# Moving the low part of the next head's key weights on VectorE behind the two parts of the key features

## The chip, the cores and the metric

The kernel runs on one core of one Trainium2 chip. The metric is the device time of one execution in microseconds (us); the median of the runs is compared. One execution was also recorded by the hardware profiler, and all rows below come from that one.

## The reference, cut to what matters

The program is a two-layer graph network on 625 nodes of 256 features. The part that matters here is the feature-map attention of the second layer (`_L1_mix_ref`), eight heads of 256 features each, with the other axis of the input being the 625 nodes:

```python
k = (inputs @ Wk[:, h] + bk[h]) * scale            # likewise q and v
phi(x) = exp(x @ proj.T - 0.5 * sum(x * x)) * (1 / sqrt(M)) + EPS_ATT
phi_q, phi_k = phi(q), phi(k)
kv = phi_k.T @ v                                   # 256 x 256 for each head
z  = phi_q @ sum_over_nodes(phi_k)
attn = (phi_q @ kv) / z
attn_out = sum over heads of attn @ Wo[h]  (+ bo)
```

In the graph convolution of the same layer the neighbours are summed with a normalised adjacency matrix; that matrix is prepared beside the first five heads.

## The kernel before, in words

**Precision.** Every matrix product of the heads is made in three passes. An operand is split into a high part (rounded, tile name ending in `_hi`) and a low part (the rest, `_lo`); the passes are high by high, low left by high right, high left by low right (`PASSES`, and the helper `product`, whose matmuls all carry line 139). A low part is one subtraction, the helper `rest`, whose instruction carries line 118 wherever it is called.

**The heads.** `run_heads` has one program for each engine. Each is a loop over the heads with the same body, `head(h)`, and the engines are kept in step by semaphores. The first five heads are one loop with the adjacency steps, two more are a loop without them, the last stands alone. Heads are counted from 0 here. In the rows the raw and split key and query weights are `first_head_raw`, `g_w_hi` and `g_w_lo` (the key weights, WK, share a buffer with other layers, and so do the query weights, WQ), the exponentials of the key features are `g_xn` (called `exp_k` in `run_heads`), and their two parts are `heads_phi_k_hi` (line 1670) and `heads_phi_k_lo` (line 1672). Nodes are in 5 tiles of 125.

**TensorE in a head**, in order: the half squared norms of the keys (`g_aux`, line 1846); the key features before the exponential (`g_rt<-..heads_kT..`); the query features, first half, closed by line 1830; then the product of values' input with the key features, `pxT`, in two blocks of 15 matmuls, each block high by high, low inputs by high features, high inputs by low features (it waits for `pk_ready`, counts 1 and 2 of the head); the query features, second half; the small `g_aux` matmuls of line 1870, which wait for `px_lo`; the products with Wv and Wo; the next head's keys and queries in between; the output.

**ScalarE in a head**: the high part of the next key weights; five exponentials (line 1783, then `uk_exp`); first half of the query features' exponential; the high part of the next query weights; in the first five heads the high part of one adjacency tile (line 1790, waits for `adj_ready`); the high part of `pxT` (line 1792, then `px_hi`); and more.

**VectorE in a head** before the change: the low part of the next head's key weights (`weights_low(h + 1, WK)`, line 1668's call); the wait for `uk_exp`; high and low part of the key features; the shift of the next value weights (line 1005); the low part of the next query weights; in the first five heads the adjacency tile (line 1661, then `adj_ready`); the wait for `px_hi` and the low part of `pxT` (line 1679, then `px_lo`); and the rest of the head. Engines take their own instructions in program order.

**SyncE** reloads the raw weights: it waits for `w_lo` of a matrix and then fetches that matrix for the head after, in the order WK, WQ, WV, WO.

Of the kernel before, what the change touches and what calls it, by code (L numbers as in the profile page):

```python
# [54 lines left out]
WQ, WK, WV, WO = range(4)  # L55
# [53 lines left out]
def halves(ap):  # L109

    return ap.rearrange("p (c n) -> p c n", c=2)
# [1414 lines left out]
def run_heads(nc, inp, g):  # L1526
# [10 lines left out]
    with ExitStack() as ctx:  # L1537
# [66 lines left out]
        @block.vector  # L1604
        def _(dve):
            own = Own(dve, vec)
            def sum_squares(h, what):

                dve.wait_ge(squared, h * 4 + (2 * what + 2))
                sq, to = (k_sq, k_sum) if what == 0 else (q_sq, q_sum)  # L1610
                nc.vector.tensor_tensor(to[:], sq[:, 0], sq[:, 1], ALU.add).then_inc(summed, 1)  # L1611
                if what:
                    dve.wait_ge(summed, h * 2 + 2)
                    nc.vector.tensor_tensor(q_half[:], q_sum[0:HALF], q_sum[HALF:P], ALU.add).then_inc(q_sum_ready, 1)  # L1614
                    dve.wait_ge(q_sum_ready, h * 3 + 1)
                    nc.vector.tensor_copy(q_sum_split[0:HALF], q_half[:]).then_inc(q_sum_ready, 1)
                    dve.wait_ge(q_sum_ready, h * 3 + 2)
                    nc.vector.tensor_tensor(q_sum_split[HALF:P], q_half[:], q_sum_split[0:HALF].bitcast(F32), ALU.subtract).then_inc(q_sum_ready, 1)

            def key_bias(h):  # L1620
                dve.wait_ge(aux_done, h * 2 + 1)
                nc.vector.tensor_copy(sqk[:], aux[0:R, 0:T]).then_inc(sqk_ready, 1)

            def first_qk_low(what, f):
                dve.wait_ge(fm_free, 2 * what + f + 1)
                parts, whole = ((kT_parts, kT), (qT_parts, qT))[what]
                rest(nc.vector, parts, whole, (slice(None), f)).then_inc(qk_lo, 1)

            first_qk_low(0, 0)
            first_qk_low(0, 1)  # L1630
            sum_squares(0, 0)
            own.settle()
            own.add(nc.vector.tensor_copy(feature0[:], g.xn[:, :, 0:1]))
            own.add(nc.vector.memset(g.xn_parts[0][:, :, 0:1].bitcast(F32), 1.0))
            own.add(nc.vector.memset(g.xn_parts[1][:, :, 0:1].bitcast(F32), 0.0))
            own.settle()
            key_bias(0)
            first_qk_low(1, 0)
            first_qk_low(1, 1)
            sum_squares(0, 1)  # L1640

            def weights_low(h, m):
                dve.wait_ge(w_hi[m], h + 1)
                rest(nc.vector, wgt[m], raw[m]).then_inc(w_lo[m], 1)

            def low_part(h, what, f):

                dve.wait_ge(fm_free, h * 6 + (2 * what + f + 1))
                parts, whole = ((kT_parts, kT), (qT_parts, qT))[what]
                rest(nc.vector, parts, whole, (slice(None), f)).then_inc(qk_lo, 1)  # L1650

            def adjacency_low(t):

                dve.wait_ge(adj_hi, t + 1)
                rest(nc.vector, g.adj, g.edges, (slice(None), bass.ds(t, 1))).then_inc(adj_lo, 1)

            def adjacency(t):

                dve.wait_ge(dinv_in, 16)
                tile = g.edges[:, bass.ds(t, 1)]  # L1660
                nc.vector.scalar_tensor_tensor(tile, tile, g.deg[:, bass.ds(t, 1)], dinv_row[:].unsqueeze(1), ALU.mult, ALU.mult).then_inc(adj_ready, 1)

            def neighbours_low(f):
                dve.wait_ge(agg_hi, KB - f)
                nc.vector.tensor_tensor(halves(g.xT_parts[1][:, f]), fm[f][:, :, 0:CH], halves(g.xT_parts[0][:, f].bitcast(F32)), ALU.subtract)

            def head(h, last=False, with_adjacency=False):
                weights_low(h + 1, WK)
                dve.wait_ge(uk_exp, h + 1)
                nc.vector.tensor_single_scalar(phi_k[0][:], exp_k[:], EPS, ALU.add).then_inc(pk_ready, 1)  # L1670
                dve.wait_ge(pk_ready, h * 2 + 1)
                nc.vector.scalar_tensor_tensor(phi_k[1][:], exp_k[:], EPS, phi_k[0][:].bitcast(F32), ALU.add, ALU.subtract).then_inc(pk_ready, 1)  # L1672
                if not last:
                    shift_head_values(dve, nc.vector, g, h + 1)
                weights_low(h + 1, WQ)
                if with_adjacency:
                    adjacency(h)
                dve.wait_ge(px_hi, h + 1)
                nc.vector.tensor_tensor(pxT[1][:].rearrange("p k m -> p (k m)"), rt[0][:],
                                        pxT[0][:].rearrange("p k m -> p (k m)").bitcast(F32), ALU.subtract).then_inc(px_lo, 1)  # L1680
                if with_adjacency:
                    adjacency_low(h)

                dve.wait_ge(aux_done, h * 2 + 2)
                z = aux[:, Z0:Z0 + 2 * KB].rearrange("p (k a) -> p k a", k=KB)[:, :, 0]
                nc.vector.tensor_copy(kvo[0][:, :, D], z).then_inc(z_ready, 1)
                dve.wait_ge(z_ready, h + 1)
                nc.vector.tensor_tensor(kvo[1][:, :, D], z, kvo[0][:, :, D].bitcast(F32), ALU.subtract)
                if last:
                    own.add(nc.vector.tensor_copy(g.xn_parts[0][:, :, 0:1], feature0[:]))  # L1690
                    own.settle()
                    rest(nc.vector, g.xn_parts, feature0, (slice(None), slice(None), slice(0, 1))).then_inc(restored, 1)

                dve.wait_ge(fm_free, h * 6 + (UQ + 2))
                nc.vector.tensor_single_scalar(phi_q[0][:], exp_q[:], EPS, ALU.add).then_inc(pq_ready, 1)
                dve.wait_ge(kvt_done, h + 1)
                whole = rt[1][:].rearrange("p (k m) -> p k m", k=KB)
                nc.vector.tensor_copy(kvT[0][:], whole).then_inc(kvt_hi, 1)
                dve.wait_ge(kvt_hi, h + 1)
                rest(nc.vector, kvT, whole).then_inc(kvt_lo, 1)  # L1700
                dve.wait_ge(pq_ready, h * 2 + 1)
                nc.vector.scalar_tensor_tensor(phi_q[1][:], exp_q[:], EPS, phi_q[0][:].bitcast(F32), ALU.add, ALU.subtract).then_inc(pq_ready, 1)
                if not last:
                    weights_low(h + 1, WV)
                    low_part(h + 1, 0, 0)
                dve.wait_ge(kvo_done, h + 1)
                nc.vector.tensor_copy(kvo[0][:, :, 0:D], rt[2][:].rearrange("p (k m) -> p k m", k=KB)).then_inc(kvo_hi, 1)
                dve.wait_ge(kvo_hi, h + 1)
                nc.vector.tensor_tensor(kvo[1][:, :, 0:D], rt[2][:].rearrange("p (k m) -> p k m", k=KB),
                                        kvo[0][:, :, 0:D].bitcast(F32), ALU.subtract).then_inc(kvo_lo, 1)  # L1710
                if not last:
                    low_part(h + 1, 0, 1)
                    sum_squares(h + 1, 0)
                else:
                    for f in (1, 0):
                        neighbours_low(f)
                for t in range(T):
                    dve.wait_ge(out_done, h * T + (t + 1))
                    bank = rt[OUT_BANK[t]]
                    nc.vector.reciprocal(rec[:, t:t + 1], bank[0:R, D:D + 1]).then_inc(rec_ready, 1)  # L1720
                    dve.wait_ge(rec_ready, h * T + (t + 1))
                    dve.wait_ge(out_free, h * T + (t + 1))
                    nc.vector.scalar_tensor_tensor(g.att[:, t], bank[0:R, 0:D], rec[:, t:t + 1], g.att[:, t], ALU.mult, ALU.add).then_inc(out_free, 1)  # L1723
                if not last:
                    weights_low(h + 1, WO)
                    low_part(h + 1, 1, 0)
                    key_bias(h + 1)
                    sum_squares(h + 1, 1)
                    low_part(h + 1, 1, 1)

            with dve.Fori(0, T) as h:
                head(h, with_adjacency=True)
            with dve.Fori(T, H - 1) as h:
                head(h)
            head(H - 1, last=True)

        @block.scalar
# [605 lines left out]
```

## Time and profile before

| what | value |
|---|---|
| median of 3 runs | 678.16 us (677.79 to 678.4) |
| profiled execution, its own time | 678.88 us |
| span of its trace | 677.1 us |
| TensorE busy (matmul / weight load) | 657.6 us, 97% / 634.3 us |
| VectorE, ScalarE, GpSimd busy | 501.6, 389.2, 111.6 us |
| mean granted clock of TensorE | 0.992 of full speed |

The span is what the trace covers; 1.8 us of the execution lie around it. Busy time of an engine is an average over stages. Instructions of VectorE and ScalarE that follow one another without a wait overlap a little in the records, so that the distance between two starts, not the recorded duration, is what one of them takes from its engine's time.

### The profile page before, as it was taken

The page shows a single profiled execution, that of the slowest core. Times are in us where ns is not written, and L with a number is a line of the kernel's source. Part 1 is how long each engine was busy: PE and PEld are TensorE (multiplying, and loading weights), DVE is VectorE, ACT ScalarE, POOL GpSimd, SP SyncE. Part 2 cuts the span into 40 slices and gives each one's busy share as a digit, 9 for nine tenths or more (in the row PEclk, how much of TensorE's full clock was granted, in tenths as well). Part 3 has the DMA queues.
Part 4 walks back from the last instruction along what each step waited for, and adds up shares of the span by engine and source line. Part 5 has one row for each costly group of instructions (what it writes and reads, how often), then busy time and mean ns, then how long its engine had stood idle before and what let it go on. Part 6 is the DMA issues. An engine that isn't in the chain of part 4 may idle for free.

```text
span 677.1 us, 12839 instructions
## 1 busy us (share of the span) xinstructions
PE 657.6 (97%) x4754; PEld 634.3 (94%) x4754; DVE 501.6 (74%) x1048; ACT 389.2 (57%) x662; POOL 111.6 (16%) x130
## 2 busy tenths in 40 slices
PE   8999999999999999899999999999999999999996
PEld 8999999899899998899999999999989789988996
DVE  7899999998566555788888888787746523748563
ACT  7867776998465655556647546555313242365551
POOL 1004022003153354200000000000003042123320
PEclk9999999999899998999999999999999999999998
DMA  4100002000352200211111111110027000042101
GB/s 134 29 1 1 2 1 75 1 1 1 95 191 76 61 18 1 71 32 42 51 46 39 54 46 39 45 42 30 1 68 218 10 9 1 0 129 61 45 1 39
DMA packets 32268, 30.66 MB, mean 45 GB/s; under 512 B 5058, under 2 KB 30329, under 8 KB 32228
## 3 DMA queue, kind: packets, MB, share of 16 engines
q1 hardware_dynamic: 32227, 30.13, 14.5%
q8 instruction: 25, 0.41, 0.3%
q14 instruction: 16, 0.12, 0.1%
HBM read 29.47 MB, written 0.65 MB: 44 GB/s over the span
## 4 chain that ended last, share of the span: by engine, by line
PE 46%; DVE 10%; issue 9%; POOL 4%; ACT 3%; DMA 1%; DVEq 0%; POOLq 0%; ACTq 0%
PE g_fm L139 16%; PE g_rt L139 11%; PE g_fm L1423 5%; PE g_rt L2204 4%; PE g_rt L1438 3%; PE g_fm L2179 3%; DVE heads_phi_k_lo L1672 2%; POOL ffn_w_lo L118 2%; POOL g_w_lo L118 2%; PE g_aux L1846 1%; DVE heads_q_sum L1611 1%; DVE heads_q_half L1614 1%; DVE heads_phi_k_hi L1670 1%; DVE heads_qT_lo L118 1%; DMA ffn_raw<-in_L_ffn_W 1%
## 5 line engine op out<-in xcount | busy, mean ns | idle before, releaser
L779 PE MATMUL g_fm<-count_src_space,count_dst_space 125*125 125x313 bf16 x640 | 108.4, 298 | 0.2 <-DVE count_src_space L488 0.2
L118 DVE TENSOR_TENSOR ffn_hid_lo<-ffn_hid,ffn_hid_hi 128x628 fp32r<-128x628 f32 x56 | 51.1, 915 | 55.6 <-ACT ffn_hid L1351 55.6
L779 PEld LDWEIGHTS g_fm<-count_src_space,count_dst_space 125*125 125x125 bf16 x640 | 86.3, 137 | 1.6 <-DVE count_src_space L488 0.8
L485 DVE TENSOR_SCALAR count_dst_space<-count_node_no,count_dst_f 125x626 bf16<-125x626 f16 x160 | 54.5, 378 | 0.1
L779 PE MATMUL g_rt<-count_src_space,count_dst_space 125*125 125x313 bf16 x160 | 47.7, 298 | 0.0
L1351 ACT ACTIVATE ffn_hid_hi<-g_fm,g_affine 128x628 fp32r<-128x628 f32 x32 | 28.0, 875 | 30.5 <-PE g_fm L1423 26.8
L664 ACT ACTIVATE count_src_space<-count_away,count_field,count_neg_field 125x314 bf16<-125x314 f16 x70 | 39.2, 638 | 0.0
L1989 POOL MEMSET g_edges<- 128x6 f32 x1 | 0.1, 105 | 225.6 <-DVE layer_att L1723 225.6
L118 POOL TENSOR_TENSOR ffn_w_lo<-ffn_raw,ffn_w_hi 128x512 fp32r<-128x512 f32 x19 | 26.4, 1392 | 51.9 <-DVE ffn_w_hi L1180 51.9
L656 ACT ACTIVATE count_away<-count_node_no,count_neg_column 125x314 f16<-125x314 f16 x70 | 32.9, 550 | 0.3
L488 DVE TENSOR_SCALAR count_src_space<-count_node_no,count_column,count_field 125x314 bf16<-125x314 f16 x90 | 32.3, 359 | 0.0
L1351 ACT ACTIVATE ffn_hid_hi<-g_fm,first_par_col 128x628 fp32r<-128x628 f32 x24 | 18.9, 786 | 21.1 <-PE g_fm L1423 20.5
L139 PE MATMUL g_fm<-g_xT_hi,g_w_hi 128*128 128x314 f32 x144 | 28.4, 312 | 1.2 <-ACT heads_kT L1764 0.7
L139 PE MATMUL g_fm<-g_xT_lo,g_w_hi 128*128 128x314 f32 x144 | 27.8, 308 | 0.6 <-DVE g_xT_lo L278 0.6
L139 PE MATMUL g_fm<-g_xT_hi,g_w_lo 128*128 128x314 f32 x144 | 27.9, 309 | 0.0
L1351 ACT ACTIVATE ffn_hid<-g_fm,g_affine 128x628 f32<-128x628 f32 x32 | 27.8, 868 | 0.0
L118 POOL TENSOR_TENSOR g_w_lo<-first_w,g_w_hi 128x512 fp32r<-128x512 f32 x15 | 20.0, 1342 | 35.2 <-DVE g_w_hi L1180 35.2
L1753 ACT ACTIVATE heads_q_sq<-g_fm,first_head_hb_col 128x628 f32<-128x628 f32 x14 | 11.0, 787 | 24.4 <-PE g_fm L139 24.4
L1771 ACT ACTIVATE g_xT<-g_fm 128x628 f32<-128x628 f32 x16 | 11.1, 696 | 23.8 <-PE g_fm L1830 23.8
L1264 DVE SCALAR_TENSOR_TENSOR g_x<-g_rt,ffn_gate,g_x 125x256 f32<-125x256 f32 x60 | 24.5, 474 | 0.0
L139 PEld LDWEIGHTS g_fm<-g_xT_hi,g_w_hi 128*128 128x128 f32 x144 | 22.0, 189 | 2.0 <-ACT heads_kT L1764 1.0
L139 PEld LDWEIGHTS g_fm<-g_xT_lo,g_w_hi 128*128 128x128 f32 x144 | 22.7, 189 | 1.1 <-DVE g_xT_lo L278 1.1
(451 smaller groups left out, 1914.1 us busy)
## 6 DMA issues: line engine op xcount, KB each, us to landing
first_w<-in_L_ffn_expert_w SPq DMA_DIRECT2D x9, 256.0 KB, 4.7
ffn_raw<-in_L_ffn_expert_w SPq DMA_DIRECT2D x9, 256.0 KB, 2.7
first_w<-in_L_ffn_W SPq DMA_DIRECT2D x8, 256.0 KB, 3.2
ffn_raw<-in_L_ffn_W SPq DMA_DIRECT2D x8, 256.0 KB, 3.7
first_head_raw<-in_L_mix_Wk SPq DMA_DIRECT2D x8, 256.0 KB, 2.7
first_head_raw<-in_L_mix_Wq SPq DMA_DIRECT2D x8, 256.0 KB, 2.8
first_head_raw<-in_L_mix_Wv SPq DMA_DIRECT2D x8, 256.0 KB
first_head_raw<-in_L_mix_Wo SPq DMA_DIRECT2D x8, 256.0 KB, 2.6
```

The costliest lines, as they stand in the source:

```text
L118: return engine.tensor_tensor(lo[at], whole[at], hi[at].bitcast(F32), ALU.subtract)
L139: mm = nc.tensor.matmul(to, left(i, k), right(j, k)[:, at], start=n == 0 and k == 0, stop=n == 2 and k == blocks - 1 and not more)
L485: ins = nc.vector.tensor_scalar(hot_dst[:, i, :], node_no[:], dst_f[:, c:c + 1], None, ALU.is_equal)
L488: ins = nc.vector.tensor_scalar(hot_src[:, i, :], node_no[:, 0:LO + 1], column[:, c:c + 1], field[:, c:c + 1], ALU.is_equal, ALU.mult)
L656: nc.scalar.activation(away[:, n], node_no[:, 0:LO + 1], ACT.Abs, bias=neg_column[:, c:c + 1]).then_inc(away_ready, 1)
L664: nc.scalar.activation(hot_src[:, i, :], away[:, n], ACT.Relu, bias=field[:, c:c + 1], scale=neg_field[:, c:c + 1]).then_inc(src_hot, 1)
L779: mm = nc.tensor.matmul(cnt[t][0:R, 0:LO], hot_dst[:, i, t * R:(t + 1) * R], hot_src[:, i, 0:LO], start=first, stop=last)
L1264: ins = nc.vector.scalar_tensor_tensor(g.x1[:, t], rt[b][0:R, at:at + D], gate[:, t, bass.ds(e, 1)], g.x1[:, t], ALU.mult, ALU.add)
L1351: nc.scalar.activation(halves(to[:, k]), fm[k][:, :, 0:CH], ACT.Relu, bias=bias, scale=scale).then_inc(done, 1)
L1423: mm = nc.tensor.matmul(fm[f][:, c, 0:CH], w[s][m][i][:, k, f * P:(f + 1) * P], src[j][:, k, c * CH:(c + 1) * CH], start=n == 0 and k == 0 ...
L1438: mm = nc.tensor.matmul(rt[b][0:R, at:at + D], hid_parts[1][j][:, k, t * R:(t + 1) * R], w[s][2][i][:, k], start=n == 0 and k == 0, stop=n ...
L2204: mm = nc.tensor.matmul(rt[v % 3][0:R, 0:cols], src[i][:, k, t * R:(t + 1) * R], w[j][:, k], start=k == 0 and n == 0, stop=k == blocks - 1 ...
```

## The change

On VectorE, in every head, the subtraction that makes the low part of the next head's key weights is issued behind the two instructions that make the high and the low part of the key features. Nothing is added or removed, and no semaphore count changes. `w_lo` of the key weights is raised later in the head.

```diff
             def head(h, last=False, with_adjacency=False):
-                weights_low(h + 1, WK)
                 dve.wait_ge(uk_exp, h + 1)
                 nc.vector.tensor_single_scalar(phi_k[0][:], exp_k[:], EPS, ALU.add).then_inc(pk_ready, 1)
                 dve.wait_ge(pk_ready, h * 2 + 1)
                 nc.vector.scalar_tensor_tensor(phi_k[1][:], exp_k[:], EPS, phi_k[0][:].bitcast(F32), ALU.add, ALU.subtract).then_inc(pk_ready, 1)
+                weights_low(h + 1, WK)
                 if not last:
                     shift_head_values(dve, nc.vector, g, h + 1)
                 weights_low(h + 1, WQ)
```

## Rows read from the trace of the kernel before

**Rows 1.** Busy time by stretch: us, PE, PEld, DVE, ACT, POOL, clock, DMA, GB/s

```profile
310.00:500.00 190.00, 189.58 (x1463) 187.78 (x1462) 151.99 (x263) 101.74 (x172) 0.00 (x0) 1.00 0.12 37
500.00:560.00 60.00, 59.42 (x340) 52.66 (x340) 29.70 (x53) 18.47 (x27) 15.40 (x14) 1.00 0.29 86
560.00:677.00 117.00, 108.84 (x756) 104.53 (x755) 68.86 (x149) 50.35 (x77) 27.93 (x30) 0.98 0.13 40
```

**Rows 2.** Waits of the weight loads in the heads: us in total, times, longest

```profile
PEld g_rt L139 <- DVE heads_phi_k_lo L1672: 2.1, 8, 0.3
PEld g_rt L139 <- DVE heads_phi_k_hi L1670: 0.9, 1, 0.9
```

**Rows 3.** Chain that ended last, in order of time, head 4: start, us, what

```profile
398.82 0.27 DVE g_w_lo L118
399.09 0.25 issue
```

**Rows 4.** Timeline of VectorE, head 4: start, us, instruction, idle before in brackets

```profile
398.74 0.69 DVE L118 TENSOR_TENSOR g_w_lo<-first_head_raw,g_w_hi 128x512 fp32r<-128x512 f32 x1
399.34 0.82 DVE L1670 TENSOR_SCALAR heads_phi_k_hi<-g_xn 125x1280 fp32r<-125x1280 f32 x1
400.19 1.49 DVE L1672 SCALAR_TENSOR_TENSOR heads_phi_k_lo<-g_xn,heads_phi_k_hi 125x1280 fp32r<-125x1280 f32 x1
401.60 0.68 DVE L1005 TENSOR_TENSOR first_head_raw<-first_head_raw,first_head_wv_first 128x512 f32<-128x512 f32 x1
...
402.80 0.87 DVE L1661 SCALAR_TENSOR_TENSOR g_edges<-g_edges,g_deg,first_head_dinv_row 125x628 f32 x1
405.04 0.69 DVE L1679 TENSOR_TENSOR heads_pxT_lo<-g_rt,heads_pxT_hi 128x512 fp32r<-128x512 f32 x1 [1.38 <-ACT heads_pxT_hi L1792]
```

**Rows 5.** Timeline of ScalarE, head 4

```profile
397.79 1.21 ACT L1783 ACTIVATE g_xn<-g_rt,heads_sqk 125x256 f32<-125x256 f32 x3 [0.43 <-PE g_rt L139]
...
403.81 0.72 ACT L1790 CAST layer_adj_hi<-g_edges  x1 [2.07 <-DVE g_edges L1661]
404.43 0.58 ACT L1792 CAST heads_pxT_hi<-g_rt 128x512 fp32r<-128x512 f32 x1
```

**Rows 6.** Timeline of the weight loads of TensorE, head 4

```profile
400.21 0.68 PEld L139 LDWEIGHTS g_rt<-heads_phi_k_hi,layer_xn_hi 125*128 125x128 f32 x5
400.82 0.66 PEld L139 LDWEIGHTS g_rt<-heads_phi_k_hi,layer_xn_lo 125*128 125x128 f32 x5
401.74 0.66 PEld L139 LDWEIGHTS g_rt<-heads_phi_k_lo,layer_xn_hi 125*128 125x128 f32 x5 [0.26 <-DVE heads_phi_k_lo L1672]
402.32 0.67 PEld L139 LDWEIGHTS g_rt<-heads_phi_k_hi,layer_xn_hi 125*128 125x128 f32 x5
...
406.11 0.19 PEld L1870 LDWEIGHTS g_aux<-heads_pick_first,heads_pxT_hi 128*128 128x128 f32 x1
```

**Rows 7.** Timelines of head 0: ScalarE, VectorE, matmuls and weight loads

```profile
290.27 2.02 ACT L1783 ACTIVATE g_xn<-g_rt,heads_sqk 125x256 f32<-125x256 f32 x5
...
292.94 0.69 DVE L118 TENSOR_TENSOR g_w_lo<-first_head_raw,g_w_hi 128x512 fp32r<-128x512 f32 x1
...
294.42 0.86 PE L139 MATMUL g_rt<-heads_phi_k_hi,layer_xn_hi 125*128 125x256 f32 x5 [0.63 <-DVE heads_phi_k_hi L1670]
...
299.25 0.69 DVE L1679 TENSOR_TENSOR heads_pxT_lo<-g_rt,heads_pxT_hi 128x512 fp32r<-128x512 f32 x1 [1.37 <-ACT heads_pxT_hi L1792]
...
300.29 0.19 PEld L1870 LDWEIGHTS g_aux<-heads_pick_first,heads_pxT_hi 128*128 128x128 f32 x1
```

**Rows 8.** Timelines of head 5, without adjacency: ScalarE and weight loads

```profile
430.86 0.59 ACT L1792 CAST heads_pxT_hi<-g_rt 128x512 fp32r<-128x512 f32 x1 [2.64 <-PE g_rt L139]
...
432.55 0.19 PEld L1870 LDWEIGHTS g_aux<-heads_pick_first,heads_pxT_hi 128*128 128x128 f32 x1
```

**Rows 9.** Timelines: SyncE's fetch of the key weights, ScalarE's next use

```profile
399.59 0.38 SPq L994 DMA_DIRECT2D first_head_raw<-in_L_mix_Wk  x1
...
422.47 0.62 ACT L1745 CAST g_w_hi<-first_head_raw 128x512 fp32r<-128x512 f32 x1
```

## The prediction, made before the changed kernel was run

> **What bounds the kernel now.** I read the busy time by stretch first. Across the heads TensorE is busy for 189.58 of 190 us at full clock, and behind them it stays the fullest engine, 59.42 of 60 and 108.84 of 117 us [rows 1]. So an edit on VectorE can only win what TensorE still waits for, and it costs nothing until it makes TensorE wait somewhere else. The list of waits names what is left: in the heads the weight loads waited 8 times, once in each head, for the low part of the key features, 2.1 us in all, and once, in head 0, 0.9 us for the high part [rows 2]. The moved instruction stands right in front of these two parts. The chain of waits confirms that the path runs through it in a middle head [rows 3]. Then I read one head engine by engine (head 4; heads 1 to 3 repeat it, shifted by some 26.45 us a head) [rows 4 to 6], then head 0 and a head without adjacency [rows 7, 8].
>
> How long is one stall worth? Weight loads of a group of five follow each other by 0.61 us (400.21 to 400.82). The load for the low features should so have started at 401.43, and started at 401.74; the group behind it came 0.58 later, near the usual distance [rows 6]. So TensorE loses 0.31 us there in each of heads 1 to 7, a little more than the idle time that the view prints (0.26), because loads normally run ahead.
>
> **Step 1: how much earlier the key features come, heads 1 to 7.** The moved subtraction takes a slot of 0.60 us: it starts at 398.74 and the high features at 399.34 [rows 4]. Without it VectorE is free at 398.74, but the high features also wait for the last exponential, and ScalarE ends that at 397.79 + 1.21 = 399.00 [rows 5]. The nearest row for the step from ScalarE's end to VectorE's start is the high part of pxT: 404.43 + 0.58 = 405.01, and the low part starts at 405.04 [rows 4, 5]; so 0.03 us. New start 399.03, that is 0.31 earlier, not 0.60: half of the slot is lost to a new wait for ScalarE. What is queued behind that wait on VectorE is the low features, the moved subtraction and all that follows. The low features still start 0.85 behind the high ones and take 1.49, so they end at 401.37 in place of 401.68. The old distance from that end to the load is 401.74 - 401.68 = 0.06; new load 401.43, just where it would stand unstalled. The stall goes, with nothing or up to 0.05 us left of it: 0.31 us won at this place, between 0.26 and 0.31.
>
> The Trainium skill (Perfetto Trace Analysis, Per-instruction lifecycle) says that an instruction of VectorE begins to fetch its data only once its semaphores are met, ahead of the start that the profile reports, so a released instruction has a part that a queued one hides. As an estimate with 58 cycles at 0.96 GHz from VectorE: DVE Perf Modes (the section on the TRN2 errata), that is 0.06 us, which would leave 0.25 in place of 0.31 for each head and 0.2 us less in all. The row above has 0.03 between the two engines, and the sum goes by it.
>
> **Step 2: what the later subtraction pushes back.** Everything that VectorE does behind the features until its next wait starts later. The shift of the value weights stood at 401.60, 2.26 behind the high features [rows 4]. New: 399.03 + 2.26 + 0.60 = 401.89, later by 0.29. In heads 1 to 4 the adjacency tile of line 1661 moves with it, 402.80 to 403.09; ScalarE's line 1790 waits for that tile (403.81), and pxT's high part stands behind it in ScalarE's order, 0.62 later (404.43) [rows 4, 5]. So pxT's high part moves to 404.72 although TensorE has its product 0.31 earlier, and pxT's low part ends at 405.73 + 0.29 = 406.02. The load of line 1870 waits for it: with 0.05 to 0.06 for the release it starts at 406.07 or 406.08, where the gain of step 1 would have put it at 406.11 - 0.31 = 405.80 [rows 6]. So the next stall gives back 0.27 of the 0.31. What is left is 0.04, up to 0.10 because the first load no longer has the 0.1 to 0.15 us of running ahead; I take 0.06 for each of the four heads, 0.25 in all, with bounds 0.0 and 0.4.
>
> **Step 3: head 0.** There the exponentials end at 290.27 + 2.02 = 292.29, before VectorE reaches the place at 292.94, so the whole slot of 0.60 is won for the high features, and TensorE, which stood idle for 0.63 in front of them and is free at 293.79, follows by 0.60 (294.42 to 293.82) [rows 7]. But the shift and the adjacency tile then stand where they stood, so pxT's low part still ends at 299.25 + 0.69 = 299.94 and line 1870 loads at 300.00 at the earliest, against 300.29 before [rows 7]. Head 0 brings 0.30, bounds 0.2 and 0.35.
>
> **Step 4: heads 5, 6 and 7.** They have no adjacency step. pxT's high part waits for TensorE itself (idle 2.64 before it, released by PE) [rows 8], and so moves forward with TensorE. Its low part ended 0.03 + 0.69 behind 431.45, at 432.17, before the load at 432.55; both move together. Nothing is given back: 3 x 0.31 = 0.93, bounds 0.75 and 0.96.
>
> **What costs nothing, and its cover.** The low key weights come 2.5 us later in the head; TensorE needs them for the next head's keys only some 6 us behind. SyncE waits for them before it fetches the next key weights (399.59), and the fetches of WQ, WV and WO are queued behind that; the fetch moves to about 402.15, and ScalarE reads what it brings at 422.47 [rows 9], so 20 us of room become 17.5. The query weights' fetch, in line behind it, moves by some 0.3 us. If one of these covers were gone, the load would be on the path; I see nothing that uses it up.
>
> **Sum.** 0.30 + 0.25 + 0.93 = 1.48, rounded to 1.45 us for the small rest in step 1. The profiled execution took 678.88 (span 677.1 and 1.8 around it); it would take 677.4. It lies 0.7 above the median of the runs; the difference is the same against either, so 678.16 - 1.45 = 676.7 us. Behind the heads all work follows TensorE or what it releases, so that I carry the gain through whole; a small loss there is in the range.
>
> **The rivals.**
> (a) The full gain: pxT is not late, and every head wins its stall. 0.60 for head 0 and 7 x 0.31 = 2.77, 675.4 us. For it speaks that 2.1 and 0.9 us are what the waits list [rows 2]. Against it: line 1790 waits for line 1661 in order, in five of the heads [rows 5]. Chance 0.07.
> (b) The high features do not come earlier in heads 1 to 7, and the change ends slower. The chain prints 0.25 of "issue" ahead of them, from 399.09 on [rows 3]; if that is a latency of the high features behind ScalarE's end at 399.00 and not the rest of the slot, they stay at 399.34. Then nothing is won in heads 5 to 7, and in heads 1 to 4 the adjacency tile is late by a whole slot, 0.60: pxT's low part ends at 406.33, line 1870 loads at 406.38 in place of 406.11, and each head loses 0.27, 1.1 in all; head 0 still wins 0.30. Time 678.16 + 0.8 = 679.0. The point from which a middle head loses: a start of the high features later than 0.26 us before the old one. Against it: the distance is 0.60 also in head 0, where the exponential had ended 0.65 earlier than VectorE was there (292.29 against 292.94 [rows 7]), so 0.60 is the slot. Chance 0.08.
> (c) The gain is there and part of it is lost: the stall of step 1 keeps 0.1 us, or the stages behind the heads hold an absolute time (a fetch, or the clock, which is at 0.98 in the last stretch [rows 1]). Some 0.8 us, 677.4. Chance 0.2.
> (d) It does nothing that can be measured because VectorE's order is not what sets the features: excluded by the rows of head 4, so within (b).
>
> **How the numbers follow.** My forecast, 676.7, has 0.65. Its own range is 676.4 to 677.0 by the bounds (0.95 to 1.7, rounded out by the scatter of the runs, which span 0.6 us). 0.2% of the time is 1.36 us, about what a measurement of this kernel can tell from no change; the forecast stands just beyond it, so with scatter it falls beyond in some three of four cases less the low half of its bounds: 0.46 of the 0.65. With (a) 0.07, faster is 0.53. (c), most of (b), and the rest of the forecast make 0.43 for within 0.2%. Slower by over 0.2%: 0.04, from (b) with a longer latency. The range that should hold in 8 of 10: 676.0 to 678.0; it takes in (c) and leaves out (a) and (b).
>
> **What would show it.** In the trace of the changed kernel: the high features of head 4 start some 0.3 us earlier against the exponential before them, directly behind it, and 0.60 earlier in head 0. The list of waits of the weight loads has no more 0.3 us for the low features in heads 1 to 7. In its place line 1870 waits for pxT's low part, about 0.25 us, in heads 0 to 4 and not in heads 5 to 7. The distance from head to head falls by 0.3 us where there is no adjacency and by less than 0.1 where there is. I would be wrong if VectorE needs much more than 0.03 us to start behind ScalarE, if the adjacency tile is not what pxT waits for, or if a stall at line 1870 costs more than its start tells.

## The result, and the profile after

The changed kernel takes 675.36 us (median of 6 runs, 674.19 to 677.05) against 678.22 us before (6 runs, 677.79 to 678.61): ratio 0.9956, 95% interval 0.9945 to 0.9968. It is 2.9 us faster where 1.45 were forecast, and it lies under the stated range. Its profiled execution took 674.19 us, span 672.5.

The first view is again the busy time by stretch (columns as in [rows 1]), for two of the stretches shown of before and three short ones.

```profile
310.00:500.00 190.00, 189.79 (x1463) 187.98 (x1462) 152.47 (x263) 100.26 (x169) 0.10 (x1) 1.00 0.12 37
560.00:672.50 112.50, 104.08 (x734) 99.75 (x732) 68.06 (x148) 49.61 (x76) 27.91 (x30) 0.99 0.14 42
...
182.00:185.40 3.40, 3.22 (x21) 2.72 (x20) 2.67 (x7) 2.30 (x3) 1.28 (x1) 1.00 0.93 289
267.30:270.70 3.40, 3.31 (x27) 2.95 (x27) 3.16 (x11) 0.77 (x2) 1.37 (x4) 1.00 0.00 0
663.00:666.40 3.40, 3.40 (x31) 3.40 (x30) 1.74 (x5) 0.00 (x0) 0.00 (x0) 1.00 0.12 30
```

The same view of the kernel before, in stretches that were not read for the prediction:

```profile
182.00:185.40 3.40, 3.40 (x15) 3.40 (x14) 2.69 (x6) 1.35 (x2) 0.41 (x1) 0.50 0.85 257
267.30:270.70 3.40, 3.19 (x16) 3.17 (x16) 3.09 (x9) 0.00 (x0) 0.06 (x1) 0.50 0.00 0
666.70:670.10 3.40, 3.40 (x18) 3.40 (x17) 0.97 (x2) 0.00 (x0) 0.00 (x0) 0.51 0.12 31
```

Here is half of the answer. In the profiled execution of before TensorE's clock was at its lower level (0.50, 1.2 GHz) three times for 3.4 us, twice ahead of the heads and once near the end; in that of the changed kernel it stayed at the upper one in all these places. Both kernels run the same instructions up to VectorE's first moved one, which stands in head 0 (292.94 in the kernel before [rows 7]), so the first two of these places lie ahead of anything that was changed.

Second view, where the heads begin and end: the first weight load of line 1846 in head 0 and the first matmul of line 2204 behind the heads. The kernel before, then the changed one:

```profile
286.83 1.20 PEld L1846 LDWEIGHTS g_aux<-heads_minus,heads_k_sum 128*125 128x125 f32 x10
...
501.92 0.48 PE L2204 MATMUL g_rt<-g_w_hi,g_xT_hi 128*125 128x512 f32 x1 [0.17 <-DVE layer_att L1723]
```

```profile
284.97 1.20 PEld L1846 LDWEIGHTS g_aux<-heads_minus,heads_k_sum 128*125 128x125 f32 x10
...
498.66 0.48 PE L2204 MATMUL g_rt<-g_w_hi,g_xT_hi 128*125 128x512 f32 x1 [0.17 <-DVE layer_att L1723]
```

The heads took 501.92 - 286.83 = 215.09 us and now take 498.66 - 284.97 = 213.69: 1.40 us less, at full clock in both [rows 1]. Of the 4.6 us between the two spans (677.1 and 672.5), 1.86 lie ahead of the heads, where the instructions are the same, and 1.34 behind them.

Third view, the waits of the weight loads in the heads, which answers to [rows 2], and head 4 on VectorE, ScalarE and the weight loads, which answers to [rows 4 to 6]:

```profile
PEld g_aux L1870 <- DVE heads_pxT_lo L1679: 1.2, 5, 0.3
...
PEld g_rt L139 <- DVE heads_phi_k_hi L1669: 0.3, 1, 0.3
PEld g_rt L139 <- DVE heads_phi_k_lo L1671: 0.3, 1, 0.3
```

```profile
395.46 1.20 ACT L1783 ACTIVATE g_xn<-g_rt,heads_sqk 125x256 f32<-125x256 f32 x3 [0.44 <-PE g_rt L139]
...
401.77 0.72 ACT L1790 CAST layer_adj_hi<-g_edges  x1 [2.36 <-DVE g_edges L1661]
402.39 0.58 ACT L1792 CAST heads_pxT_hi<-g_rt 128x512 fp32r<-128x512 f32 x1
```

```profile
396.69 0.83 DVE L1669 TENSOR_SCALAR heads_phi_k_hi<-g_xn 125x1280 fp32r<-125x1280 f32 x1 [0.21 <-ACT g_xn L1783]
397.55 1.49 DVE L1671 SCALAR_TENSOR_TENSOR heads_phi_k_lo<-g_xn,heads_phi_k_hi 125x1280 fp32r<-125x1280 f32 x1
398.96 0.69 DVE L118 TENSOR_TENSOR g_w_lo<-first_head_raw,g_w_hi 128x512 fp32r<-128x512 f32 x1
...
400.77 0.86 DVE L1661 SCALAR_TENSOR_TENSOR g_edges<-g_edges,g_deg,first_head_dinv_row 125x628 f32 x1
403.00 0.69 DVE L1679 TENSOR_TENSOR heads_pxT_lo<-g_rt,heads_pxT_hi 128x512 fp32r<-128x512 f32 x1 [1.37 <-ACT heads_pxT_hi L1792]
```

```profile
398.49 0.66 PEld L139 LDWEIGHTS g_rt<-heads_phi_k_hi,layer_xn_lo 125*128 125x128 f32 x5
399.10 0.65 PEld L139 LDWEIGHTS g_rt<-heads_phi_k_lo,layer_xn_hi 125*128 125x128 f32 x5
...
403.75 0.19 PEld L1870 LDWEIGHTS g_aux<-heads_pick_first,heads_pxT_hi 128*128 128x128 f32 x1 [0.25 <-DVE heads_pxT_lo L1679]
```

The high key features start at 396.69, 0.03 behind the end of the exponentials (395.46 + 1.20), and VectorE is idle for 0.21 in front of them: it waits for ScalarE, as worked out. The load for the low features follows the one ahead of it by 0.61, unstalled. In its place line 1870 waits, 5 times, 1.2 us in all, once in each head with adjacency.

### The profile page after: what moved, and what is told of

Its sections match the earlier page's. It is cut to its first block, busy times and chain, and to the rows that moved or that the text cites. A ratio compares the mean times of both kernels' runs of the same rounds, so it can differ in the third digit from the quotient of the medians.

```text
span 672.5 us, 12839 instructions
## 1 busy us (share of the span) xinstructions
PE 652.2 (97%) x4754; PEld 628.9 (94%) x4754; DVE 501.8 (75%) x1048; ACT 389.3 (58%) x662; POOL 111.8 (17%) x130
## 4 chain that ended last, share of the span: by engine, by line
PE 53%; issue 7%; POOL 4%; DVE 4%; ACT 3%; DMA 1%; SPq 0%; POOLq 0%; DVEq 0%; ACTq 0%
PE g_fm L139 18%; PE g_rt L139 15%; PE g_fm L1423 5%; PE g_rt L2204 4%; PE g_rt L1438 3%; PE g_fm L2179 3%; POOL g_w_lo L118 2%; POOL ffn_w_lo L118 1%; PE g_aux L1846 1%; DMA ffn_raw<-in_L_ffn_Wo 1%; PE g_rt L1495 1%; PE g_fm L2270 1%; PE g_fm L1830 1%; PE g_aux L1870 1%; ACT ffn_hid_hi L1351 1%
## 5 line engine op out<-in xcount | busy, mean ns | idle before, releaser
L2012 DVE TENSOR_TENSOR conv_aggT_lo<-g_fm,conv_aggT_hi 128x628 fp32r<-128x628 f32 x8 | 6.5, 807 | 22.6 <-ACT conv_aggT_hi L2106 22.6
```

## The experiments

Two theories stood against each other. **Order**: the new order is worth 1.4 us, all of it in the heads, and the rest of the 2.9 is TensorE's clock, which differs from execution to execution. **The clock follows the order**: the change itself raises the clock, or the heads carry more than their rows show. "Equal clock" below is one straight-line fit of time against mean granted clock over all 229 timed executions of this study, with one offset for each kernel (repeats of one kernel pooled); its slope is 0.36 us for each 0.001 of clock (+-0.03), and its offsets carry +-0.2 to 0.4 (two standard errors). The line is coarse: fitted to the kernel before alone its slope is 0.27, to the changed kernel alone 0.40, and the kernel before has a median of 678.4 us at 0.991 and of 678.3 at 0.995. What the heads take in a trace needs no such line, and is the firmer number.

**c1, c8: the kernel before against itself.** No edit.

> The kernel before, unchanged, timed against itself. Order theory (the new order is worth 1.4 us in the heads; what the medians differ beyond that is TensorE's clock, which was granted at half speed for three inner stretches of the profiled execution of before and for none of the changed one, and which falls as it does whatever the order): this kernel shows executions with different numbers of such stretches too, a spread of up to 3 us, near 678 with three and near 675.6 with none. Rival (the clock follows the order of VectorE's work): every execution lies at 678.2 with a granted clock of 0.992, as the six of before did.

> The kernel before once more, for the clock: 678.5 us and a mean granted clock of 0.992 if the clock is a property of the kernel; a mean anywhere between 0.990 and 0.996 and a time that goes with it if it is chance.

c1 took 678.66 us (12 runs, ratio 0.9997, 0.9986 to 1.0008), c8 678.73 (11 runs, 1.0001, 0.9991 to 1.0010). Their executions run from 677.2 to 680.2 us at a granted clock from 0.996 to 0.989. So an unchanged kernel spreads over 3 us with its clock, which the six tight runs of the first comparison did not show; the rival's "every execution at 678.2" is wrong. But over all 122 executions of this kernel only 7 had a clock of 0.996 or more, and the fastest took 676.28 us; none came near the 675.6 that I had expected for a full clock. c8's executions had a mean clock of 0.9935 and its median stayed where it was, which decides nothing between a clock of the kernel's own and chance.

**c2, c6, e1: the changed kernel again.** No further edit.

> The changed kernel once more. Order theory: at an equal granted clock 1.4 us under the kernel before; from its first matmul of line 1846 in head 0 to the first of line 2204 its trace takes 213.7 us as in the first trace, 1.4 under before. Rival: a clock of 0.996 to 0.999 again in nearly all executions and 2.8 us under before.

> The changed kernel a third time, for the clock. Order theory: at an equal granted clock 1.4 to 1.6 us under before, whatever the mean clock of its executions. Rival (the clock follows the order): its mean granted clock is above that of the kernel before by 0.002 or more, as in the first two comparisons (0.996 and 0.994 against 0.992), and the medians differ by 2.4 us or more.

> The changed kernel a fourth time, to pool its granted clock. Chance: its executions may now have a mean clock as low as the 0.992 to 0.993 of the kernel before, and then its median lies 1.4 to 1.8 us under before. Clock tied to the changed order or to the shorter duration: mean clock 0.994 to 0.996 again and 2.4 to 2.9 us under before. At an equal clock 1.4 to 1.7 us in both cases, and 213.7 to 213.8 us in the heads.

Times, and the profiled execution of each cut at the same two instructions as above: what lies ahead of the heads, the heads, what lies behind them (all in us), and at which of the three places the clock was low (near 182, near 268 and near 665 us; "long" where it lasted about twice as long).

| run | kernel | median | median before | ratio, 95% interval | ahead | heads | behind | low clock at |
|---|---|---|---|---|---|---|---|---|
| result | before | 678.22 | | | 286.83 | 215.09 | 175.18 | 182, 268, 665 |
| c1 | before | 678.66 | 678.48 | 0.9997 (0.9986 to 1.0008) | 287.90 | 215.17 | 173.73 | 182 long, 268 |
| c8 | before | 678.73 | 678.57 | 1.0001 (0.9991 to 1.0010) | 284.93 | 215.18 | 175.39 | 665 |
| result | changed | 675.36 | 678.22 | 0.9956 (0.9945 to 0.9968) | 284.97 | 213.69 | 173.84 | none |
| c2 | changed | 676.07 | 678.48 | 0.9974 (0.9958 to 0.9989) | 284.98 | 213.81 | 175.01 | 665 |
| c6 | changed | 675.65 | 678.57 | 0.9964 (0.9951 to 0.9977) | 287.68 | 213.77 | 175.35 | 182 long, 268, 665 |
| e1 | changed | 675.62 | 678.68 | 0.9965 (0.9951 to 0.9979) | 286.12 | 213.76 | 173.82 | 182 |

The heads repeat within 0.12 us in each kernel: 215.09 to 215.18 before, 213.69 to 213.81 changed. Ahead of the heads and behind them the traces differ by the low places alone: with the same ones the two kernels agree within 0.4 us there, and without the last one what lies behind the heads takes 173.73 us before (c1) and 173.82 and 173.84 changed. So the new order wins its 1.4 us in the heads, and nothing more behind them. Within the changed kernel the time goes with the clock, from 678.7 us at 0.988 to 674.2 at 0.999. At an equal clock it lies 1.67 +- 0.22 us under before, as the order theory has it. What speaks for the rival is the mean clock: 0.9947 +- 0.0011 over its 34 executions and 0.9926 +- 0.0003 over the 122 of before, and 2.4 to 3.1 us between the medians, each time. In each of the four comparisons the changed kernel's mean (0.9939 to 0.9962) lay above every mean of the kernel before (0.9918 to 0.9935), and c6 came out as the rival had forecast it, e1 nearly so (3.06 us in place of 2.4 to 2.9); in c2 only 6 of 12 executions had a clock of 0.996 or more, where the rival wanted nearly all. So the clock's share came with this kernel every time, and it is not shown to be chance.

Two traces with the same pattern of the clock make the comparison without a fit: c8 and c2, both at full clock until the last 15 us. Their spans are 675.5 and 673.8, 1.7 us apart, of which 1.37 lie in the heads (215.18 and 213.81). Where the heads begin and end, and the three places, in c8 (the kernel before), then in c2 (the changed kernel):

```profile
284.93 1.20 PEld L1846 LDWEIGHTS g_aux<-heads_minus,heads_k_sum 128*125 128x125 f32 x10
...
500.11 0.48 PE L2204 MATMUL g_rt<-g_w_hi,g_xT_hi 128*125 128x512 f32 x1 [0.17 <-DVE layer_att L1723]
...
182.00:185.40 3.40, 3.21 (x20) 2.72 (x19) 2.53 (x7) 2.42 (x4) 1.32 (x2) 1.00 0.97 315
267.30:270.70 3.40, 3.30 (x28) 2.94 (x27) 3.16 (x11) 0.80 (x2) 1.41 (x4) 1.00 0.00 0
663.00:666.40 3.40, 3.40 (x17) 3.07 (x16) 1.60 (x3) 0.00 (x0) 0.00 (x0) 0.56 0.02 5
```

```profile
284.98 1.20 PEld L1846 LDWEIGHTS g_aux<-heads_minus,heads_k_sum 128*125 128x125 f32 x10
...
498.79 0.47 PE L2204 MATMUL g_rt<-g_w_hi,g_xT_hi 128*125 128x512 f32 x1 [0.15 <-DVE layer_att L1723]
...
182.00:185.40 3.40, 3.25 (x21) 2.74 (x20) 3.08 (x7) 2.35 (x3) 1.29 (x1) 1.00 0.98 311
267.30:270.70 3.40, 3.30 (x28) 2.94 (x27) 3.16 (x11) 0.77 (x2) 1.38 (x3) 1.00 0.00 0
663.00:666.40 3.40, 3.40 (x21) 3.40 (x20) 1.02 (x4) 0.00 (x0) 0.00 (x0) 0.56 0.04 9
```

And the changed kernel in c6 had its clock down at two of the places of before (columns the same, longer stretches), so the new order doesn't keep the clock up in every execution:

```profile
179.00:183.00 4.00, 4.00 (x24) 4.00 (x24) 2.89 (x5) 2.44 (x4) 0.00 (x0) 0.64 0.77 203
183.00:187.00 4.00, 4.00 (x17) 4.00 (x17) 2.66 (x5) 1.64 (x2) 2.87 (x3) 0.51 1.07 361
265.00:273.00 8.00, 7.79 (x43) 6.95 (x42) 6.69 (x16) 3.20 (x5) 1.73 (x4) 0.79 0.00 1
```

**c4 and c5: the new order in some heads alone.** c4 has it in the three heads without adjacency, c5 in the five with it; c4's edit (c5 has the two conditions exchanged):

```diff
             def head(h, last=False, with_adjacency=False):
-                weights_low(h + 1, WK)
+                if with_adjacency:
+                    weights_low(h + 1, WK)
                 dve.wait_ge(uk_exp, h + 1)
...
+                if not with_adjacency:
+                    weights_low(h + 1, WK)
                 if not last:
```

> The new order in the three heads without adjacency alone; heads 0 to 4 keep the old one. By the steps of the prediction: 3 x 0.31 = 0.93 us less than before in the heads, 214.2 us, no wait at line 1870. If the adjacency heads carried more of the gain than forecast (rival: the full gain of 2.8), this one brings under half of the changed kernel's gain.

> The new order in the five heads with adjacency alone; the last three keep the old one. By the steps of the prediction: 0.30 for head 0 and 0.04 to 0.10 for each of heads 1 to 4, 0.5 us under before in the heads (214.6 us), with 5 waits at line 1870 (1.2 us) and 3 waits for the low key features (0.3 each) left. With c4 (heads 5 to 7 alone) it should add up to the changed kernel's 1.4. If heads do not add up, the sum of the two is off by more than 0.2.

c4: 676.21 us (ratio 0.9971, 0.9960 to 0.9982), heads 501.20 - 286.93 = 214.27 us. c5: 676.64 (0.9976, 0.9965 to 0.9986), heads 500.98 - 286.33 = 214.65. Against 215.15, the mean of the three traces of before, that is 0.88 and 0.50 us, forecast 0.93 and 0.50, and they add up to 1.38. The waits of c4 and of c5:

```profile
PEld g_rt L139 <- DVE heads_phi_k_lo L1673: 1.4, 5, 0.3
...
PEld g_rt L139 <- DVE heads_phi_k_hi L1671: 0.9, 1, 0.9
```

```profile
PEld g_aux L1873 <- DVE heads_pxT_lo L1682: 1.2, 5, 0.2
PEld g_rt L139 <- DVE heads_phi_k_lo L1673: 1.0, 4, 0.3
```

The wait at the small matmuls (line 1873 here) belongs to the heads with adjacency, the whole gain of 0.3 to those without. In c5, 3 of the 4 waits for the low features are the last heads and the fourth is head 0. The medians moved by 2.3 and 1.9 us, again more than the heads: the mean clock was 0.9947 in both. At an equal clock they are 1.35 +- 0.33 and 0.98 +- 0.37 us under before.

**c3 and c7: the subtraction behind the adjacency tile.**

```diff
                 weights_low(h + 1, WQ)
                 if with_adjacency:
                     adjacency(h)
+                weights_low(h + 1, WK)
                 dve.wait_ge(px_hi, h + 1)
```

> The low part of the key weights is moved further, behind the adjacency tile (in the last three heads: behind the low query weights). If the stall at line 1870 in heads 0 to 4 comes from the adjacency tile that the subtraction pushes back, it goes: the low part of the product of line 1679 comes earlier by a slot of 0.60 us, its 5 waits (1.2 us in all) vanish, and the heads take 1.3 us less than in the changed kernel, 212.4 us. If that stall has another cause (the first load of line 1870 itself, ScalarE's own order), the heads stay at 213.7. Time at equal clock 1.3 us under the changed kernel, or equal to it.

> The order with the subtraction behind the adjacency tile again. Its heads take 212.3 us, 2.8 under before. Its first executions had a mean clock of 0.991. If the clock is one of chance, it may now be elsewhere between 0.990 and 0.997; at an equal clock 2.6 us under before. If the clock follows the order of the work, it stays at 0.991.

c3's waits, and VectorE in its head 1:

```profile
PEld g_rt L139 <- DVE heads_phi_k_hi L1669: 0.3, 1, 0.3
PEld g_rt L139 <- DVE heads_phi_k_lo L1671: 0.3, 1, 0.3
```

```profile
323.47 0.87 DVE L1661 SCALAR_TENSOR_TENSOR g_edges<-g_edges,g_deg,first_head_dinv_row 125x628 f32 x1
324.26 0.68 DVE L118 TENSOR_TENSOR g_w_lo<-first_head_raw,g_w_hi 128x512 fp32r<-128x512 f32 x1
325.72 0.69 DVE L1679 TENSOR_TENSOR heads_pxT_lo<-g_rt,heads_pxT_hi 128x512 fp32r<-128x512 f32 x1 [0.78 <-ACT heads_pxT_hi L1792]
```

Line 1870 waits no more. The heads take 212.32 us in c3 and 212.61 in c7, 2.8 and 2.5 under before and 1.4 and 1.1 under the changed kernel: the adjacency tile was the cause, and the subtraction fits into the time that VectorE is idle ahead of pxT's low part. This is the full gain of rival (a), made by another edit. The medians do not show it: they are 676.33 and 676.29 us (ratios 0.9965, 0.9951 to 0.9978, and 0.9965, 0.9948 to 0.9981), no better than the changed kernel, because the mean clock of these 18 executions was 0.9925. At an equal clock they are 2.47 +- 0.27 us under before and 0.8 under the changed kernel, and they hold the lowest time of the study, 673.24 us. By its heads this order is the better one. c3 also speaks against a clock that goes with the shorter program: the shortest one had the lower clock. (c3 had 0.9910 and c7 0.9932, with one and the same program.)

**d1: the subtraction in both places.**

```diff
             def head(h, last=False, with_adjacency=False):
+                dve.wait_ge(w_hi[WK], h + 2)
+                rest(nc.vector, wgt[WK], raw[WK])
                 dve.wait_ge(uk_exp, h + 1)
```

> The subtraction stands both in front of the key features and behind them (the same values written twice), so the features come as late as before and what is behind them comes a slot of 0.60 us later. This is the price that the prediction's rival (b) put on the slot: in heads 0 to 4 the load of line 1870 waits 0.27 us beyond its old place (0.3 in head 0), nothing in heads 5 to 7: 215.1 + 1.4 = 216.5 us in the heads. If the slot in front costs nothing because the features are bound by something else, or the slot behind costs nothing, the heads stay at 215.1 or below.

Its waits:

```profile
PEld g_rt L139 <- DVE heads_phi_k_lo L1673: 2.1, 8, 0.3
PEld g_aux L1872 <- DVE heads_pxT_lo L1681: 1.3, 5, 0.3
...
PEld g_rt L139 <- DVE heads_phi_k_hi L1671: 0.9, 1, 0.9
```

Heads 502.86 - 286.43 = 216.43 us, forecast 216.5; median 680.07 (ratio 1.0014, 0.9998 to 1.0031), at an equal clock 1.25 +- 0.35 over before. Both stalls stand side by side, and the slot behind has the price that the working gave it.

**d2 and d3: does the clock go with the duration?** Two fills of an unused tile ahead of VectorE's last instruction, in the changed kernel (d2) and in the one before (d3):

```diff
-                for t in range(T):
+                for t in range(T - 1):
                     add_last(t)
+                for _ in range(2):
+                    own.add(nc.vector.memset(g.xn[:], 0.0))
+                    own.settle()
+                add_last(T - 1)
```

> The changed kernel with two extra fills of an unused tile on VectorE ahead of its last instruction, 1 to 2 us, behind TensorE's last matmul but one group; TensorE's work is untouched. It asks whether TensorE's clock goes with the whole duration of the program. If it does, the mean granted clock falls from 0.995 to the 0.992 of the kernel before, which lasts as long. If the clock is chance or goes with the heads, it stays near 0.995, and the time is that of the changed kernel plus the delay.

> The kernel before with the same two fills at its end. If the clock goes with the duration, its mean moves away from 0.992; if not, it stays at 0.992 and the time is before plus the delay of 1 to 2 us.

d2: 677.07 us (0.9978, 0.9968 to 0.9988), mean clock 0.9932 +- 0.0016; d3: 678.87 (1.0005, 0.9996 to 1.0013), 0.9935 +- 0.0011. The clock of the changed kernel fell part of the way to that of before and that of before did not fall; neither is clear of its error, and with 677.07 us the changed kernel did not yet last as long as that of before (678.45). The fills took 2.6 us on VectorE (start to start of its last two instructions in d3: 673.85 - 670.53 = 3.32 in place of 0.71) but, at an equal clock, cost only 0.3 and 0.5 us, less than the 1 to 2 us that I had expected. The trace of the changed kernel shows room for them: its output transfers run until some 671.5 us, 4 us behind VectorE's last instruction, which ends at 666.96 + 0.48 = 667.44. The experiment is inconclusive on the clock.

## Why the prediction was right or wrong

**Step 1, the features come 0.31 earlier: right.** Released 0.03 us behind ScalarE, unstalled load at 0.61. The estimate that stood beside it, from the Trainium skill (Perfetto Trace Analysis, Per-instruction lifecycle, with the 58 cycles of VectorE: DVE Perf Modes, The TRN2 errata), would have put 0.06 there; the traces have 0.03, and the measurement decides. (With 0.06 in place of 0.03 the gain would have been 0.28; the 0.25 written beside it adds the two.)

**Step 2, the adjacency heads give it back: right.** Heads 1 to 4 kept 0.04 to 0.07 of their 0.31 us: from the load of line 1846 in head 1 to that in head 2 the distance fell from 26.44 to 26.40 us (forecast 0.06 less), with the forecast wait of 0.25. c5 and c3 show the cause by leaving the other heads alone and by taking the tile out from behind the subtraction.

**Step 3, head 0 brings 0.30:** head 0 to head 1 went from 27.36 to 27.01 us, 0.35, at the upper bound. The high features start at 291.07, 0.61 earlier against the start of the heads, and line 1870 loads at 298.14, which is 300.00 on the clock of the trace before (1.86 later), as worked out.

**Step 4, 3 x 0.31 = 0.93:** 0.88 in c4.

**The covered costs: right.** No wait of TensorE, ScalarE or VectorE for the low key weights or for their fetch appears in the heads, in any run with the new order. (From the start of the fetch to ScalarE's next use rows 9 have 22.9 us before and 20.3 with the shift, where the prediction wrote 20 and 17.5.)

**The sum in the heads: right within 0.1.** 1.45 forecast, 1.40, 1.34 to 1.46 over the four traces of the changed kernel against the mean of 215.15. Behind them the gain was carried through whole, as forecast.

**The step that failed is the last of the sum: "the difference is the same against either".** It took the 1.45 us of the trace over to the median, which supposes that the two kernels' executions have the same granted clock. The profiled clock of 0.992 stood in front of me and I read the 0.98 of the last stretch only as a small loss in rival (c). Runs of before had scattered by 0.6 us, and I took this for the whole scatter; c1 and c8 show 3 us. (Its own range has a slip beside it: 678.16 - 0.95 is 677.2 and not 677.0.) Of the 2.9 us, 1.67 +- 0.22 are the change at an equal clock. The mean clocks differ by 0.0021, worth 0.0021 x 0.36 / 0.001 = 0.8 us. The remaining 0.4 us or so is the shape of the spread: 21 of 34 executions of the changed kernel had a clock of 0.996 or more, and 7 of 122 before, and a median steps from one group to the other. The 0.2 to 0.3 us between 1.67 and the 1.40 of the heads is no larger than the error of the fit. It does not stand behind the heads: the 0.4 us by which c8 and c2 differ there (175.39 and 175.01) lie within the 175.01 to 175.64 that the traces with a low clock at the last place have, whatever the order (d2 and d3 with their fills aside), and without that place c1 (the kernel before) and e1 (the changed one) have the same distance from here to the end of their spans, 676.8 - 503.07 = 173.73 and 673.7 - 499.88 = 173.82:

```profile
503.07 0.46 PE L2204 MATMUL g_rt<-g_w_hi,g_xT_hi 128*125 128x512 f32 x1 [0.16 <-DVE layer_att L1723]
...
499.88 0.47 PE L2204 MATMUL g_rt<-g_w_hi,g_xT_hi 128*125 128x512 f32 x1 [0.16 <-DVE layer_att L1723]
```

**Rival (a)** has the time (2.77 forecast, 2.9 measured) and not the mechanism: it needs line 1870 not to wait, and it waits 5 times. Only c3 and c7 have that gain. **Rival (b)** is excluded by the 0.03 us; its price of the slot holds in d1. **Rival (c)** pointed to the clock with the wrong sign.

**What stays open** is why the changed kernel's executions had the higher clock. The slow stretches of the profiled executions lie at 182 and 267 us and near the end, the first two ahead of any changed instruction, so within one execution the new order cannot have moved them, and in none of the fourteen traces does the clock fall inside the heads. TensorE had done the same there in both kernels: 8.53 us busy in 172 to 182 in either, at a clock of 1.00, before it fell in one and not in the other. The Trainium skill (TensorE: Matmul & The Clock Gate, Part 1) says that the gate judges recent activity on a timer that does not restart with the kernel, and that the place of a change therefore varies from run to run; by that rule the spread of one kernel is expected, and the traces agree: the kernel before had its low clock at 182, 268 and 668 us in the first trace and at 664 alone in c8. It would not by itself give one kernel more of the good executions. A clock of 0.996 or more in 21 of 34 executions against 7 of 122 is too much for chance if the executions are independent, and no run here shows whether they are. A link between the length of the program and the point at which the next execution starts is left too; c3 speaks against it, d2 weakly for it. So half of the measured 2.9 us has a cause, and for the other half only its carrier, the clock, is shown.

## What to carry to other kernels

When one engine is 99% busy and an edit is worth a few tenths of a percent, compare the clock of the executions before comparing their times, and take the verdict from the distance between two fixed instructions in the trace (here repeatable to 0.1 us, 0.3 in c3 and c7). That distance tells what the mechanism is worth; whether a share of the clock comes with the change as well, only repeated medians of both kernels can tell. When an instruction is moved back out of the way of one product, follow the engine's order to the next instruction that another engine waits for: here four heads of eight gave back nearly all that they had won and head 0 about half, and one step further down there was an idle time of 1.4 us that takes the moved instruction for nothing (c3).

## What the runs showed of the hardware that was not expected

TensorE's clock fell from the upper to the lower of its two levels for some 3.4 us (in c1, c3 and c6, between 179 and 187 us, for about twice as long) in a kernel that keeps it busy for 97% of the time, at the same few places of the program and in some executions only. What the engine did before it fell was not always patchy: at the last place in c8 it is recorded as busy without a gap (the ends of matmuls are modelled) for the 10 us before and all through the fall:

```profile
652.00:662.00 10.00, 10.00 (x73) 9.69 (x72) 4.82 (x9) 5.45 (x10) 0.00 (x0) 1.00 0.00 0
663.00:664.00 1.00, 1.00 (x5) 0.67 (x4) 1.00 (x2) 0.00 (x0) 0.00 (x0) 0.70 0.00 0
664.00:665.00 1.00, 1.00 (x7) 1.00 (x6) 0.60 (x2) 0.00 (x0) 0.00 (x0) 0.50 0.00 0
```

What such a stretch costs depends on the place. The heads begin at 284.93 to 284.98 us without one, at 286.12 to 286.43 with the one at 182 us (1.1 to 1.5 us more), and at 286.80 to 286.93 with the one at 268 us as well (some 0.4 to 0.8 more); with the last one what lies behind the heads is 1.1 to 1.9 us longer. Half speed for 3.4 us would cost 1.7 us if nothing else were waited for there. Over all executions one straight line gives 0.36 us for each 0.001 of the mean clock, a span of about 4 us between 0.988 and 0.999, more than this change is worth.
